# Attention and sparse mixture of experts: the order of the units, the maker of the weights' high parts, and the reload at the end

### Which function is being tuned?

```python
x = x + attention(layernorm(x), ctx)     # 16 heads of 8, 77 keys, softmax, output projection
def ffn(xt):                             # of layernorm(x), added to x at the end
    gates = softmax(xt @ Wg)             # 8 experts
    idx1 = argmax(gates); idx2 = argmax of the others
    w1, w2 = gate1 / (gate1 + gate2 + 1e-9), gate2 / (gate1 + gate2 + 1e-9)
    pos1, pos2 = place of the token in its expert's queue (first choices ahead of second ones)
    keep = pos < 512                     # capacity of an expert
    xe[e, pos] = the kept tokens
    h = gelu(xe @ W1[e] + b1[e])         # 128 -> 512
    ye = h @ W2[e] + b2[e]               # 512 -> 128
    return ye[idx1, pos1] * w1 * keep1 + ye[idx2, pos2] * w2 * keep2
```

### What does the change do?

- Order of the units: experts 0 and 1 dense on both halves with expert 2's first half among them (five units), four sparse units, then the second half of expert 2 and both halves of expert 7.
- The high parts of w1 and w2 of experts 2 to 7 are made by ACT in attention steps k = 2 to 8, one or two blocks in a step, ahead of the `high_x2` of that step; POOL makes only the rest, and its blocks stand earlier between the calls of `norm2`.
- Routing: the index of the slots is turned (`invert_choices`) after step 8 instead of 10, its rows come at 11 instead of 12, half of its input is made by ACT; gates one step sooner; the dense results are turned and combined two steps sooner at first.
- End: SP alone reloads `mixed_rows`; it is gated and added ahead of the last unit's result, which `combine_last` adds; the store goes in three pieces.

```diff
-FIRST_UNITS = [(e, h) for h in range(HALVES) for e in range(3)]
+FIRST_UNITS = [(0, 0), (1, 0), (2, 0), (0, 1), (1, 1)]
-LAST_UNITS = [(7, h) for h in range(HALVES)]
+LAST_UNITS = [(2, 1), (7, 0), (7, 1)]
...
-        CHOICE_AT, SECOND_AT, SPOTS_AT, CHUNKS_AT, ROWS_AT, ROOT_AT, GATES_AT, KEPT_AT = 5, 6, 7, 8, 12, 13, 16, 17
-        TANH_AT, SQUARE_AT, PLACE_AT, INVERT_AT = 11, 15, 6, 10
+        CHOICE_AT, SECOND_AT, SPOTS_AT, CHUNKS_AT, ROWS_AT, ROOT_AT, GATES_AT, KEPT_AT = 5, 6, 7, 8, 11, 12, 15, 16
+        TANH_AT, SQUARE_AT, PLACE_AT, INVERT_AT, PARTS_AT = 11, 14, 6, 8, 10
...
+        ACT_HIGHS_FROM = 2
+        ACT_HIGHS = {2: [(2, 0)], 3: [(2, 1), (3, 0)], 4: [(3, 1), (4, 0)], 5: [(4, 1), (5, 0)],
+                     6: [(5, 1), (6, 0)], 7: [(6, 1), (7, 0)], 8: [(7, 1)]}
...
-        TURN_AT = {max(KEPT_AT - 1 + 2 * m, HCH * (m + 1)): m for m in range(UNITS - 1)}
+        TURN_AT = {max(KEPT_AT - 2 + 2 * m, HCH * (m + 1)): m for m in range(UNITS - 1)}
...
             for h in range(HALVES):
                 tt = slice(h * HT, (h + 1) * HT)
-                sp.dma_start(mixed[:, 0, tt, :], mixed_v[0, :, tt, :]).then_inc(mixed_loaded[h], 16)
-            for h in range(HALVES):
-                tt = slice(h * HT, (h + 1) * HT)
-                sp.wait_ge(out_half, h + 1)
-                sp.dma_start(out_v[:, tt, :], X1[:, tt, :]).then_inc(stored, 16)
+                for c in reversed(range(TOP_K)):
+                    sp.dma_start(mixed[:, c, tt, :], mixed_v[c, :, tt, :]).then_inc(mixed_loaded[h], 16)
+            for n, (a, b) in enumerate(OUT_TILES):
+                sp.wait_ge(out_ready, n + 1)
+                sp.dma_start(out_v[:, a:b, :], X1[:, a:b, :]).then_inc(stored, 16)
...
-                nc.gpsimd.tensor_scalar(hi[:, e, :], raw[:, u, :], 1.0, 1.0, ALU.mult, ALU.mult)\
-                    .then_inc(w_hi_done, 1)
-                pool.wait_ge(w_hi_done, n)
+                if e < ACT_HIGHS_FROM:
+                    nc.gpsimd.tensor_scalar(hi[:, e, :], raw[:, u, :], 1.0, 1.0, ALU.mult, ALU.mult)\
+                        .then_inc(w_hi_done, 1)
+                    pool.wait_ge(w_hi_done, n)
+                else:
+                    pool.wait_ge(w_hi_act_done, n - 2 * ACT_HIGHS_FROM)
...
+            def high_weights(e, second):
+
+                raw, hi, loaded = ((w1_raw, w1_hi, w1_loaded), (w2_raw, w2_hi, w2_loaded))[second]
+                act.wait_ge(loaded[e % 2], 16 * (e // 2 + 1))
+                nc.scalar.activation(hi[:, e, :], raw[:, e % 2, :], ACT.Copy).then_inc(w_hi_act_done, 1)
...
+                for e, second in ACT_HIGHS.get(k, []):
+                    high_weights(e, second)
 
                 for j in DRAIN_HIDDEN.get((k, FIRST), []):
                     hidden(j)
...
+                if n == PARTS_AT:
+                    flat3 = "p j n e -> p (j n e)"
+                    act.wait_ge(chunks_done, 1)
+                    act.wait_ge(tokens_set, 1)
+                    nc.scalar.activation(row_parts[:, 0].rearrange(flat3), in_chunk[:].rearrange(flat3), ACT.Copy,
+                                         scale=token[:, 0:1]).then_inc(parts_done, 1)
...
+            gate_mixed(0)
+            copy_out(UNITS - 1)
+            gate_mixed(1)
...
+            def combine_last():
+
+                m = UNITS - 1
+                dve.wait_ge(y_turned, m + 1)
+                dve.wait_ge(mixed_added, 1)
+                turned_y = y_turn_bank.rearrange("p (t e) -> p t e", e=EMB)
+                for j in range(HT):
+                    t = half_of(m) * HT + j
+                    at = t * EXPERTS + expert_of(m)
+                    last = nc.vector.scalar_tensor_tensor(
+                        out=X1[:, t, :], in0=turned_y[:, j, :], scalar=gate[:, at:at + 1], in1=X1[:, t, :],
+                        op0=ALU.mult, op1=ALU.add)
+                    if j % 2 == 1:
+                        last.then_inc(out_ready, 1)
...
-            combine(UNITS - 1)
             for h in range(HALVES):
                 add_mixed(h)
+            combine_last()
```

More of the change, by code:

```diff
@@ L230, in xattn_moe @@
         w2_loaded = sems("w2_loaded0 w2_loaded1")
-        w_hi_done, w1_split, w2_split = sems("w_hi_done w1_split w2_split")
+        w_hi_done, w_hi_act_done, w1_split, w2_split = sems("w_hi_done w_hi_act_done w1_split w2_split")
         up_done, gelu_done, h_hi_done, h_hi_dve_done, h_done, down_done = sems(
@@ L236, in xattn_moe @@
             "xe_turned xe_hi_done xe_done y_out y_turned y_used")
-        mixed_gated, mixed_first, out_half, stored = sems("mixed_gated mixed_first out_half stored")
+        mixed_gated, mixed_first, out_ready, stored = sems("mixed_gated mixed_first out_ready stored")
+        mixed_added, mixed_pool_gated = sems("mixed_added mixed_pool_gated")
         mixed_done = sems(" ".join(f"mixed_done{i}" for i in range(SPARSE)))
@@ L275, in xattn_moe @@
         COPY_OUT_AT = {HCH * (m + 1) + 2: m for m in range(UNITS - 1)}
-        TURN_AT = {max(KEPT_AT - 1 + 2 * m, HCH * (m + 1)): m for m in range(UNITS - 1)}
+        TURN_AT = {max(KEPT_AT - 2 + 2 * m, HCH * (m + 1)): m for m in range(UNITS - 1)}
         COMBINE_AT = {min(n + 2, STEPS - 1): m for n, m in TURN_AT.items()}
         LOGITS_LAG = 5
+        OUT_TILES = [(0, HT), (HT, HT + 2), (HT + 2, TILES)]
         FIRST, MIDDLE, LAST = range(3)
@@ L358, in _ @@
             load_w2(4)
+            load_w1(5)
             write_rows(1)
-            load_w1(5)
+            load_w2(5)
+            load_w1(6)
             write_rows(2)
-            load_w2(5)
+            load_w2(6)
+            load_w1(7)
             write_rows(3)
[L364 to L370, removed]
             load_w2(7)
+            for t in range(HT, TILES):
+                write_rows(t)
             for i in range(SPARSE):
@@ L376, in _ @@
                 tt = slice(h * HT, (h + 1) * HT)
-                sp.dma_start(mixed[:, 0, tt, :], mixed_v[0, :, tt, :]).then_inc(mixed_loaded[h], 16)
-            for h in range(HALVES):
-                tt = slice(h * HT, (h + 1) * HT)
-                sp.wait_ge(out_half, h + 1)
-                sp.dma_start(out_v[:, tt, :], X1[:, tt, :]).then_inc(stored, 16)
-            sp.wait_ge(stored, 16 * HALVES)
+                for c in reversed(range(TOP_K)):
[3 more added lines that the diff above has]
+                sp.dma_start(out_v[:, a:b, :], X1[:, a:b, :]).then_inc(stored, 16)
+            sp.wait_ge(stored, 16 * len(OUT_TILES))
         @block.gpsimd
@@ L405, in _ @@
             link(nc.gpsimd.iota(small_i[:, 0:1], [[0, 1]], base=0, channel_multiplier=1))
-            link(nc.gpsimd.tensor_copy(token[:], small_i[:, 0:1]))
+            nc.gpsimd.tensor_copy(token[:], small_i[:, 0:1]).then_inc(tokens_set, 1)
             pool.wait_ge(consts_set, 1)
@@ L493, in _ @@
             split_w2(2)
+            split_w1(3)
             norm2(1)
-            split_w1(3)
+            split_w2(3)
+            split_w1(4)
             norm2(2)
-            split_w2(3)
+            split_w2(4)
+            split_w1(5)
             norm2(3)
-            split_w1(4)
+            split_w2(5)
+            split_w1(6)
             norm2(4)
-            split_w2(4)
+            split_w2(6)
             norm2(5)
+            split_w1(7)
             norm2(6)
             norm2(7)
-            split_w1(5)
+            split_w2(7)
             pool.wait_ge(chunks_done, 1)
-            flat3 = "p j n e -> p (j n e)"
-            nc.gpsimd.tensor_scalar(row_parts[:, 0].rearrange(flat3), in_chunk[:].rearrange(flat3), token[:, 0:1], 1.0,
-                                    ALU.mult, ALU.mult).then_inc(parts_done, 1)
             nc.gpsimd.tensor_tensor(row_parts[:, 1], in_chunk[:],
@@ L514, in _ @@
                 .then_inc(parts_done, 1)
-            split_w2(5)
             def fetch_rows(i):
@@ L529, in _ @@
                 fetch_rows(i)
-            for e in (6, 7):
-                split_w1(e)
-                split_w2(e)
             def send_rows(m):
@@ L670, in _, with gate_mixed @@
                     high_xe(XE_HIGH_AT[n])
[L671 to L678, removed]
+                if n == PARTS_AT:
[4 more added lines that the diff above has]
+                                         scale=token[:, 0:1]).then_inc(parts_done, 1)
+            def gate_mixed(h):
+                act.wait_ge(gates_done, 1)
                 act.wait_ge(mixed_loaded[h], 16 * TOP_K)
@@ L973, in add_mixed @@
             def add_mixed(h):
+                tt = slice(h * HT, (h + 1) * HT)
+                dve.wait_ge(y_used, UNITS - 1)
                 dve.wait_ge(gates_done, 1)
                 dve.wait_ge(mixed_loaded[h], 16 * TOP_K)
-                dve.wait_ge(y_used, UNITS - HALVES + h + 1)
                 for t in range(h * HT, (h + 1) * HT):
@@ L984, in add_mixed @@
                 dve.wait_ge(mixed_gated, h + 1)
-                tt = slice(h * HT, (h + 1) * HT)
```

(5 more changed lines are left out.)

### Where does the old version spend its time?

One profiled execution on the slowest core, in us unless ns is written; L12 is line 12 of the kernel. 1 busy time (PEld: TensorE's weight loads), 2 busy tenths in 40 slices (PEclk: granted clock), 3 DMA queues, 4 the chain that ended last, 5 costly groups with the idle time before them and its releaser, 6 DMA issues.

```text
span 145.5 us, 2957 instructions
## 1 busy us (share of the span) xinstructions
PE 124.7 (86%) x1053; PEld 96.5 (66%) x1053; DVE 107.5 (74%) x234; ACT 89.2 (61%) x167; POOL 92.8 (64%) x132
## 2 busy tenths in 40 slices
PE   6689688769999998999989999999999999997400
PEld 2247557648787777877758888888878778784200
DVE  1458986979999757729895499998976847668372
ACT  4236235423353478649976969787879787792160
POOL 8647999996797784270093778778977575573000
PEclk9969999999999999999999999999999999999955
DMA  3995001443233322112002133346101010000724
GB/s 91 264 349 176 0 7 74 147 144 113 61 103 90 97 81 68 36 36 77 0 0 72 36 54 43 61 47 48 6 0 36 19 37 18 8 9 0 219 70 144
DMA packets 15773, 10.69 MB, mean 73 GB/s; under 512 B 1440, under 2 KB 14368, under 8 KB 15760
## 3 DMA queue, kind: packets, MB, share of 16 engines
q1 hardware_dynamic: 13392, 8.14, 18.8%
q0 software_dynamic: 1024, 1.49, 6.7%
q10 hardware_dynamic: 1344, 0.89, 2.2%
HBM read 7.39 MB, written 3.74 MB: 76 GB/s over the span
## 4 chain that ended last, share of the span: by engine, by line
PE 48%; DVE 16%; POOL 16%; issue 4%; ACT 2%; DMA 2%; ACTq 0%; DVEq 0%
PE bank L1021 7%; PE score L1021 7%; PE bank L1023 7%; PE bank L1022 6%; PE score L1022 6%; PE score L1023 6%; POOL w_lo L470 4%; PE bank L1260 4%; DVE shifted L762 3%; DVE h_lo L804 2%; POOL xrow L485 2%; POOL w_hi L467 2%; DMA shifted<-mixed_rows 2%; DVE mx L751 2%; POOL Xb L445 2%
## 5 line engine op out<-in xcount | busy, mean ns | idle before, releaser
L804 DVE TENSOR_TENSOR h_lo<-score,h_hi 128x512 fp32r<-128x512 f32 x48 | 32.4, 687 | 9.7 <-ACT h_hi L621 9.0
L614 ACT ACTIVATE score<-score,pb 128x512 f32<-128x512 f32 x48 | 31.6, 661 | 9.8 <-PE score L1023 8.6
L600 ACT ACTIVATE probs<-bank 128x512 f32<-128x512 f32 x24 | 13.5, 596 | 22.9 <-PE bank L1092 22.9
L621 ACT ACTIVATE h_hi<-score 128x512 fp32r<-128x512 f32 x40 | 24.0, 599 | 1.3
L470 POOL TENSOR_TENSOR w_lo<-w_raw,w_hi 128x512 fp32r<-128x512 f32 x16 | 20.5, 1283 | 1.3
L541 POOL DMA_INDIRECT mixed_rows<-xn,row_of x16 | 15.9, 991 | 8.4 <-issue 4.4
L1021 PE MATMUL bank<-h_hi,w_lo 128*128 128x512 f32 x48 | 19.3, 403 | 1.8 <-DVE h_lo L804 1.8
L1023 PE MATMUL bank<-h_hi,w_hi 128*128 128x512 f32 x48 | 18.9, 394 | 0.0
L1022 PE MATMUL bank<-h_lo,w_hi 128*128 128x512 f32 x48 | 18.8, 391 | 0.0
L1092 PE MATMUL bank<-cst,shifted 128*128 128x128 f32 x96 | 13.5, 277 | 0.7 <-ACT probs L600 0.7
L1021 PE MATMUL score<-x_hi,w_lo 128*128 128x512 f32 x32 | 13.8, 430 | 0.0
(11 more groups left out here) (160 smaller groups left out, 261.2 us busy)
## 6 DMA issues: line engine op xcount, KB each, us to landing
w_raw<-in_w SPq DMA_DIRECT2D x16, 256.0 KB, 2.9
x_rows<-xrow SPq DMA_DIRECT2D x17, 64.0 KB, 1.6
mixed_rows<-y_sb SPq DMA_DIRECT2D x4, 256.0 KB, 5.3
X<-in_x SPq DMA_DIRECT2D x2, 256.0 KB, 4.3
shifted<-mixed_rows SPq DMA_DIRECT2D x2, 256.0 KB, 2.9
shifted<-mixed_rows ACTq DMA_DIRECT2D x2, 256.0 KB, 3.2
out<-X SPq DMA_DIRECT2D x2, 256.0 KB, 2.3
mixed_rows<-xn,row_of POOLq DMA_INDIRECT x16, 2.2
```

The lines of the kernel that those rows point to most:

```text
L600: nc.scalar.activation(probs[:, t % 2, j * QUAD * P:(j + 1) * QUAD * P], turned_bank[u % 2][:], ACT.Exp, scale=SCALE).then_inc(exp_done, 1)
L614: nc.scalar.activation(score[:, r, :], score[:, r, :], ACT.Gelu, bias=B("b1")[:, at:at + 1]).then_inc(gelu_done, 1)
L621: nc.scalar.activation(h_hi[:, r, :], score[:, r, :], ACT.Copy).then_inc(h_hi_done, 1)
L804: nc.vector.tensor_tensor(h_lo[:, r, :], score[:, r, :], h_hi[:, r, :].bitcast(f32), ALU.subtract).then_inc(h_done, 1)
```

### How fast was the old version?

| | |
|---|---|
| time, median of 3 runs | 146.8 us (146.68 to 147.0) |
| the profiled execution: time, span | 147.27 us, 145.5 us |
| busy: PE, DVE, ACT, POOL | 86%, 74%, 61%, 64% of the span |
| chain that ended last: PE, DVE, POOL | 48%, 16%, 16% of the span |

### What did the forecast say?

It took DVE as the limit in attention, TensorE from there to the last unit, and a latency chain at the end; -3.1 + 2.9 - 0.6 + 0.5 = -0.3 us gave 146.5 from 146.8 us, range 144.2 to 148.0.

### What happened to the run time?

The edit cost 0.63% of the run time.

The kernel became slower: 148.34 us (median of 20 runs, 147.14 to 149.41) against 147.21 us before (20 runs beside them), a ratio of 1.0063 with a 95% interval of 1.0037 to 1.0088. The profiled execution after took 148.84 us with a span of 147.0 us; it stands beside the one before, with 147.27 and 145.5.

The account below looks back on a forecast made before the run.

Parts of the forecast that it names:

- a gain at the end: End: rows scattered four steps sooner, so the reload lands before the last low part; span ends at 142.4, gaining 3.1 us.
- a loss in attention: Attention steps 4 to 8: ACT's blocks ahead of x_hi exceed its 0.55 us slack, about 0.6 a step, losing 2.9 us.
- the middle: From routing to the last unit: 0.6 us gained at the index's matmuls, 0.5 lost at the gathered rows.
- the matmuls of the index: Middle: 16 matmuls, two steps sooner, fall into a gap where TensorE waited for DVE; estimated gain 0.6 us.
- the gathered rows: Middle: first sparse unit starts four steps sooner, gathers only some 2 us; rows land about when wanted, losing 0.5 us.
- The prediction's faster outcome: Attention: if x_hi's lateness is hidden, the kernel ends clearly faster, at 144.2 us.
- The slower outcome: ACT's loop through norm and turn stretches more, or gathers come too late, 1.5 us more together: 148.0 us.

### Why was the prediction wrong?

The prediction weighed a gain at the end (3.1 us) against a loss in attention (2.9) and put the middle, from the routing to the last unit, at a gain of 0.1 us: 0.6 at the matmuls of the index, which tells POOL what rows to gather, less 0.5 at the gathered rows. It forecast 146.5 us, slightly faster; the kernel took 148.34, slower by 0.63% (0.37% to 0.88%). **The step that failed is the middle: it lost 3.56 us in the traces** (from the placing of the choices, which numbers the tokens of each expert, to the last low part that DVE makes, 65.19 us before, 68.75 after). Of that about 1.5 us are a fall of TensorE's clock behind a standstill, about 1.0 the wait for a chain that ends in the gathered rows, and about 1.0 the stretch behind them; the last two are estimates from the numbers below.

- **The main cause of the outcome** is that three losses, each by the place of an instruction in an engine's order, outweigh the gain at the end: ACT's weight copies ahead of x_hi in attention, the index matmuls ahead of their input with the gathers behind them, and the first combine of a dense result ahead of the first sparse unit's low part. In the traces attention lost 2.27 us and the middle 3.56, against 3.71 gained at the end. With the copies moved, TensorE's standstill filled and the combine later, the kernel took 143.98 us, a ratio of 0.9775 to the kernel before. The largest that one edit takes back is the place of the copies: moved behind x_hi, and nothing else changed, 146.42 us, faster than before (0.9921, interval 0.988 to 0.9961). That loss was forecast; those of the middle weren't.
- **Attention, said to lose 2.9 us, lost 2.27.** The mechanism held: ACT's copies take more than the slack of x_hi (the high part of the normed tile), and DVE, which waited for nothing in steps 4 to 7 before, waits 0.43 us in each of them and 0.5 more in step 8. The step grew from 4.64 to about 5.18 us, by 0.54 and not 0.6: two copies hold ACT for 1.04 us against a slack of about 0.5. The prediction's faster outcome, with x_hi's lateness hidden, was put at 144.2 us, where its own terms without that loss give 143.6; with the copies moved it was 146.42, as the middle stayed.
- **The index, said to gain 0.6 us by falling into a gap, lost.** The prediction took the gap that DVE's low part leaves and assumed that the index's input would be there. It came later, so TensorE stood still for 1.5 us. About 0.9 of that is DVE's own comparison of 128x2048, which ended at 75.38 with TensorE free at about 74.5; the last 0.5 is POOL's share of the input. It ran beside the comparison, which reads two tensors in SBUF, and took 1.54 us, and 0.62 in the kernel before, beside DVE's low parts, which read one of their two inputs from PSUM. In the profiled execution the clock then was 0.50 for 3 us. The fall costs about 1.5 us: from the placing to the last low part it took 68.75 us with it, and 68.69 with the copies moved, which had it too, but 67.24 with matmuls of no use put in the gap and 67.19 with the end alone put back as before, which both kept the clock at 1.00. The last of these stood still as long. By the times alone the filled gap isn't clearly told from the changed kernel (147.49 us, ratio 1.0043 against 1.0063, with overlapping intervals). The Trainium skill ("SBUF — State Buffer", section "Who interferes with whom") says that a DVE instruction with two SBUF inputs contends with a GpSimd instruction that reads SBUF; the trace agrees, with 1.54 against 0.62 us. That this contention is the cause was not tested by a run of its own.
- **The gathered rows, said to cost 0.5 us, are what the middle can't get below.** The prediction said that they would land about when they are wanted, from when the gathers are issued; a gather of the first rows took 2.8 us from issue to landing (the median). With the index one step later there was no standstill of that kind and no fall of the clock, but TensorE waited 1.97 us for the rows, and the kernel took 148.00 us. Whatever was done, the rows were turned no sooner than 15.3 us behind the placing of the choices. Before, with one dense unit more ahead of them, they were long there: the same point lay 20.31 us behind it, 5.6 us of which are the four steps that the change takes out (1.4 us each in the trace) and 0.44 one turning of a dense result more. So by estimate about 14.3 us were left for a chain that needs 15.3: 1.0 us that the new order of the units lost in every run here. The half clock behind the standstill made it about 2.1 (16.35); in two executions with the same standstill and the whole clock, of the kernel with the combine later and of the one with the end put back, the rows were turned at 15.37 and 15.36.
- **What the prediction left out altogether:** gates, first combine and the first low part of gathered rows now meet on DVE in one stretch, and in the profiled execution TensorE waits twice for it, 0.46 and 0.52 us. From the turning of the first rows to the last low part it took 52.40 us, before an estimated 50.90 (65.19 less the 14.3 of above). The first wait goes with the fall of the clock: with the gap filled and with the end put back, both at the whole clock, only the second is left and the stretch is 51.89 and 51.83 us, some 1.0 over the estimate. With the dense results turned two steps later both waits were gone and the stretch was 51.32 us.
- **The end, said to gain 3.1 us, gained 3.71.** The mechanism held: the additions began as soon as the last low part was done, at 139.77. The store was mis-sized: the last piece is half as large, and from the last addition (144.79) to the span's end it took 2.2 us, not 2.75. With the end alone put back as before, 3.64 us came back in the trace and the kernel took 151.39 us.
- **The slower outcome that the prediction names,** 148.0 us, allowed for 1.5 us in attention and at the gathers together, but for no loss of clock and none on DVE.

What stays open: why and how often the clock falls behind the standstill. Of four profiled executions that stood still there for 1.3 us and more, two show 3 us at about half the clock behind it and two none; of three that had work there or a shorter standstill, none. With so few that the standstill brings the fall is likely, but not shown. Nor is it known how much of the median's 1.13 us is the clock. Of the 20 executions of the changed kernel, four had a mean granted clock of 0.981 and more and took 147.14, 147.22, 147.40 and 148.55 us; the other 16 had 0.975 and less and a median of 148.6. The profiled one, with the fall, had 0.973. That fits a fall in most of them, but a mean doesn't say where the clock fell, and in some executions it is low near the start already (0.82 and 0.84 from 5 to 15 us in the profiled one of the kernel before).

### What carries over to other kernels?

Work put on an engine "with room" costs what it delays, not what it takes: the same twelve copies lost 1.9 us ahead of an instruction that a full engine waits for, and nothing behind it. When a consumer is moved ahead, follow all its inputs, each on its engine and with what runs beside it there, up to the landing of the last transfer, and count how much time the new place leaves it. And where a change moves several stages into a shorter stretch, list what each engine has to do in that stretch in its order: a wait in front of a busy engine shows there and in no average.

### What did the runs show of the hardware?

- A POOL multiplication of 128x256 took 0.62 us beside DVE subtractions with one input in PSUM and one in SBUF, and 1.54 us (the same 1.54 in the changed kernel and in all six runs) when it began 0.17 us behind a DVE comparison of 1.22 us that reads two tensors from SBUF; it ended 0.49 us behind that, so it did little before DVE was done.
- A standstill of TensorE of 1.5 us, and 1 us of 16 small matmuls behind it, were followed by some 3 us at a granted clock of 0.50 (1.2 GHz; matmuls of 128x512 then start 0.43 us apart, 0.23 at the full clock), though TensorE had been busy for 4.99 of the 5 us from 66 to 71. It wasn't so in every execution: two with the same standstill kept 1.00. With the fall the stretch from the placing of the choices to the last low part took 68.7 us, without it 67.2.
